# Second nucleus step: a sixth ScalarE halving for the first tile of each pair, VectorE's first probe on the second tile alone

## The diff under test

ScalarE makes a sixth round for the first tile of each pair that it searches. VectorE's first probe of such a pair then takes the second tile alone. The interval of the first tile is 7.5 octaves, that of the second stays at 7.56, and step factors come from small constant tiles instead of immediates. The diff, cut to its core:

```diff
@@ -1559,6 +1559,7 @@
     NEARLY = 1.0 - 2.0 ** -17
     RANGE = 7.56 * float(np.log(2.0))
     MIDDLE = RANGE - 1e-5
+    RANGES = (7.5 * float(np.log(2.0)), RANGE)
     HOPS_FIRST = 10
     HOPS_AFTER = (3, 3, 1, 3, 3, 3, 3, 3)
     room = Room(nc, k.after_keys)
@@ -1573,8 +1574,10 @@
     unused = room.take("n1_unused", [P, N], F8)
     largest8 = room.take("n1_largest8", [P, PAIR, TOP], F32)
     sums8 = room.take("n1_sums8", [P, PAIR, TOP], F32)
-    ones = room.take("n1_ones", [P, 3], F32)
-    minus_one, all_N, start_w = [ones[:, n:n + 1] for n in range(3)]
+    ones = room.take("n1_ones", [P, 8], F32)
+    minus_one, all_N = [ones[:, n:n + 1] for n in range(2)]
+    start_w = ones[:, 2:4]
+    sinhs, coshs = ones[:, 4:6], ones[:, 6:8]
 
     found = room.take("n1_found", [P, 7, 2, PAIR], F32)
     w, minus_theta, signs, excess, least, want, way = [found[:, n, :, :] for n in range(7)]
@@ -1617,6 +1620,10 @@
 
         return first_hop[t // PAIR] + t
 
+    def rounds(t):
+
+        return ROUNDS + (t >= PAIR and t % PAIR == 0)
+
     first_hop_outs = {hop_out(m) for m in range(NT)}
 
     def stored_before(o):
@@ -1784,7 +1791,7 @@
                 return what[:, t // PAIR % 2, t % PAIR:t % PAIR + 1]
 
             def scale(t, r):
-                return start_w if r == 0 else col(t, w)
+                return start_w[:, t % PAIR:t % PAIR + 1] if r == 0 else col(t, w)
 
             def count_above(t, r):
 
@@ -1812,14 +1819,14 @@
                 act.wait_ge(act_steps, ch.n)
                 ch.link(nc.scalar.activation(col(t, least), col(t, signs), ACT.Identity, bias=col(t, least)))
                 ch.link(nc.scalar.activation(col(t, way), col(t, excess), ACT.Sign, bias=col(t, least), scale=2.0))
-                move = -RANGE / 2.0 ** (r + 1)
+                move = -RANGES[t % PAIR] / 2.0 ** (r + 1)
                 if r == 0:
-                    ch.link(nc.scalar.activation(col(t, minus_theta), col(t, way), ACT.Copy, bias=MIDDLE, scale=move))
+                    ch.link(nc.scalar.activation(col(t, minus_theta), col(t, way), ACT.Copy, bias=RANGES[t % PAIR] - 1e-5, scale=move))
                 else:
                     ch.link(nc.scalar.activation(col(t, minus_theta), col(t, way), ACT.Identity,
                                                  bias=col(t, minus_theta), scale=move))
                 last = nc.scalar.activation(col(t, w), col(t, minus_theta), ACT.Exp)
-                if r < ROUNDS - 1:
+                if r < rounds(t) - 1:
                     ch.link(last)
                 else:
                     last.then_inc(searched, 1)
@@ -1890,6 +1897,10 @@
             for r in range(ROUNDS):
                 round_of(1, r)
                 copy_hop(r)
+            expect(PAIR, ROUNDS)
+            count_above(PAIR, ROUNDS)
+            add_above(PAIR, ROUNDS)
+            decide(PAIR, ROUNDS)
             for m in range(ROUNDS, HOPS_FIRST):
                 copy_hop(m)
             for p in range(NP):
@@ -1939,8 +1950,12 @@
                         add_above(two, r - 1)
                         decide(two, r - 1)
                         copy_hops(hops, r - 3, r - 2)
+                    expect(one, ROUNDS)
+                    count_above(one, ROUNDS)
+                    add_above(one, ROUNDS)
                     expect(two, ROUNDS - 1)
                     count_above(two, ROUNDS - 1)
+                    decide(one, ROUNDS)
                     add_above(two, ROUNDS - 1)
                     decide(two, ROUNDS - 1)
                     copy_hops(hops, ROUNDS - 3, len(hops))
@@ -1997,22 +2012,24 @@
                 nc.vector.tensor_scalar(nu.minus_top[:, t:t + 1], nu.top[:, t:t + 1], -1.0, None,
                                         ALU.mult).then_inc(top_ready, 1)
 
-            def probe(p):
+            def probe(p, tiles=range(PAIR)):
 
 
                 goal = nu.goal[:, p * PAIR:(p + 1) * PAIR]
-                for a, out in enumerate((nu.tie[:], nu.rank[:, 2:N + 2])):
+                for a in tiles:
+                    out = (nu.tie[:], nu.rank[:, 2:N + 2])[a]
                     ch.add(nc.vector.scalar_tensor_tensor(out, E[p % 2][a][:], mid[:, a:a + 1], E[p % 2][a][:],
                                                           ALU.is_ge, ALU.mult, accum_out=above[:, a:a + 1]))
                 dve.wait_ge(vec, ch.n)
                 ch.link(nc.vector.tensor_tensor(over, above, goal, ALU.is_ge))
 
-            def bit(p):
-
-                probe(p)
-                ch.link(nc.vector.scalar_tensor_tensor(tmp, over, -0.5, step, ALU.add, ALU.mult))
-                ch.add(nc.vector.tensor_scalar(step, step, 0.5, None, ALU.mult))
-                ch.link(nc.vector.tensor_tensor(mid, mid, tmp, ALU.add))
+            def bit(p, tiles=range(PAIR)):
+
+                probe(p, tiles)
+                at = slice(tiles[0], PAIR)
+                ch.link(nc.vector.scalar_tensor_tensor(tmp[:, at], over[:, at], -0.5, step[:, at], ALU.add, ALU.mult))
+                ch.add(nc.vector.tensor_scalar(step[:, at], step[:, at], 0.5, None, ALU.mult))
+                ch.link(nc.vector.tensor_tensor(mid[:, at], mid[:, at], tmp[:, at], ALU.add))
 
             def search_octaves(p):
 
@@ -2074,11 +2091,15 @@
                 else:
                     dve.wait_ge(searched, p * PAIR)
                     ch.link(nc.vector.reciprocal(mid, w[:, p % 2, :]))
-                width = RANGE / 2.0 ** ROUNDS
-                ch.link(nc.vector.tensor_scalar(step, mid, float(np.sinh(width)), None, ALU.mult))
-                ch.link(nc.vector.tensor_scalar(mid, mid, float(np.cosh(width)), None, ALU.mult))
+                if p == 0:
+                    width = RANGE / 2.0 ** ROUNDS
+                    ch.link(nc.vector.tensor_scalar(step, mid, float(np.sinh(width)), None, ALU.mult))
+                    ch.link(nc.vector.tensor_scalar(mid, mid, float(np.cosh(width)), None, ALU.mult))
+                else:
+                    ch.link(nc.vector.tensor_tensor(step, mid, sinhs, ALU.mult))
+                    ch.link(nc.vector.tensor_tensor(mid, mid, coshs, ALU.mult))
                 for n in range(BITS):
-                    bit(p)
+                    bit(p, range(1, PAIR) if p and n == 0 else range(PAIR))
                     if n == 1 and p and (p + 1) * PAIR + 1 < NT:
                         find_top((p + 1) * PAIR + 1)
                 look_inside(p)
@@ -2089,9 +2110,14 @@
                 settle(p * PAIR)
                 settle(p * PAIR + 1)
 
+            for a in range(PAIR):
+                width = RANGES[a] / 2.0 ** rounds(PAIR + a)
+                ch.add(nc.vector.memset(sinhs[:, a:a + 1], float(np.sinh(width))))
+                ch.link(nc.vector.memset(coshs[:, a:a + 1], float(np.cosh(width))))
             nc.vector.memset(minus_one, -1.0)
-            nc.vector.memset(all_N, float(N))
-            nc.vector.memset(start_w, float(np.exp(MIDDLE))).then_inc(consts_ready, 1)
+            for a in range(PAIR):
+                ch.link(nc.vector.memset(start_w[:, a:a + 1], float(np.exp(RANGES[a] - 1e-5))))
+            nc.vector.memset(all_N, float(N)).then_inc(consts_ready, 1)
             ch.link(nc.vector.memset(nu.rank[:, 0:2], 0.0))
             find_top(0)
             find_top(1, psL_second)
```

## The computation

```python
logits = Q @ W2 @ K.T / TAU                    # 2048 x 2048
order = jnp.argsort(-logits, axis=1)
vals = jnp.take_along_axis(logits, order, axis=1)
probs = jax.nn.softmax(vals, axis=1)
csum = jnp.cumsum(probs, axis=1)
k_i = jnp.sum(csum < P_TOP, axis=1) + 1        # P_TOP = 0.9
keep = jnp.arange(n)[None, :] < k_i[:, None]
...
return jax.nn.softmax(masked, axis=1)          # A
...
Xf = R @ Xf
Xa = A @ Xa
```

## Where the time went without the edit

| what | value |
|---|---|
| median of 3 runs | 2649.23 us (2648.21 to 2651.38) |
| profiled execution, its own time | 2651.47 us |
| its span in the trace | 2649.7 us |
| TensorE busy in the span | 2360.8 us (89%) |
| VectorE busy | 1691.8 us (64%) |
| ScalarE busy | 1235.7 us (47%) |
| from 1840 to 2280 us, VectorE / ScalarE busy per 40 us | 32.66 to 39.13 / 31.13 to 38.24 us |

### Its profile

The page is one execution under the profiler, slowest core; times in us unless marked ns, Lnnn a source line. Parts: engine busy times, 40 slices in busy tenths (PEclk is TensorE's granted clock), DMA queues, the critical chain, the costliest instruction groups (busy, mean ns, idle before and its releaser), DMA issues. The chain is left out here.

```text
span 2649.7 us, 31718 instructions
## 1 busy us (share of the span) xinstructions
PE 2360.8 (89%) x12496; PEld 1521.4 (57%) x12496; DVE 1691.8 (64%) x2379; ACT 1235.7 (47%) x1669; POOL 343.3 (13%) x249
## 2 busy tenths in 40 slices
PE   9789899999669997997999799899996999995898
PEld 4568799999337785544555355444443444442377
DVE  6830499997573334446665112799999999833845
ACT  5520699996241231212322111746898988410342
POOL 0000033333027100000000000152330000001100
PEclk9889999999889998998999899999997999997999
DMA  8140112220146113320000121111103000004512
GB/s 318 50 197 1 66 74 86 86 87 29 56 126 201 34 53 127 98 79 13 16 21 19 64 67 52 43 50 36 36 26 111 22 14 17 20 20 163 186 44 88
DMA packets 83550, 191.89 MB, mean 72 GB/s; under 512 B 11184, under 2 KB 15280, under 8 KB 79280
## 3 DMA queue, kind: packets, MB, share of 16 engines
q1 hardware_dynamic: 81088, 185.60, 20.2%
q10 hardware_dynamic: 2304, 4.20, 0.4%
HBM read 126.58 MB, written 63.18 MB: 72 GB/s over the span
## 5 line engine op out<-in xcount | busy, mean ns | idle before, releaser
L624 PE MATMUL hd_ps<-hd_V,hd_B 128*128 128x198 bf16 x4096 | 355.8, 249 | 14.1 <-DVE hd_B L568 8.5
L624 PEld LDWEIGHTS hd_ps<-hd_V,hd_B 128*128 128x128 fp8e4 x4096 | 353.8, 98 | 16.1 <-DMA hd_V<-values 5.9
L655 ACT ACTIVATE hd_B<-s1b,steep_s 128x2048 fp8e4<-128x2048 f32 x174 | 331.0, 1989 | 13.6 <-PE hd_ps L624 13.6
L1714 PE MATMUL n_banks<-X,AT 128*128 128x512 bf16 x1536 | 336.8, 379 | 0.0
L1735 PE MATMUL n_banks<-X,n_WT 128*128 128x512 f32 x512 | 255.2, 651 | 32.4 <-ACT n_WT L1832 32.4
L1714 PEld LDWEIGHTS n_banks<-X,AT 128*128 128x128 fp8e4 x1536 | 150.4, 98 | 181.6 <-issue 0.7
L1429 PE MATMUL n_banks<-X,n_WT 128*128 128x512 f32 x512 | 230.7, 599 | 7.0 <-ACT n_WT L1468 7.0
L583 DVE TENSOR_SCALAR hd_B<-s1b,minus_s 128x2048 fp8e4<-128x2048 f32 x82 | 149.1, 1881 | 137.6 <-PEq L2308 137.6
L493 PE MATMUL lo_ps<-lo_V,AT 128*128 128x264 bf16 x1536 | 182.9, 282 | 25.1 <-ACT C L485 12.9
L1735 PEld LDWEIGHTS n_banks<-X,n_WT 128*128 128x128 f32 x512 | 103.0, 209 | 151.5 <-issue 130.9
L825 PE MATMUL l_ps<-l_X,l_slots 128*128 128x512 f32 x768 | 178.9, 396 | 6.6 <-DVE l_X L818 6.6
(11 more groups left out here) (268 smaller groups left out, 3557.1 us busy)
## 6 DMA issues: line engine op xcount, KB each, us to landing
raw<-in_adjT SPq DMA_DIRECT2D x16, 1024.0 KB, 6.2
s1b<-s_rows SPq DMA_DIRECT2D x16, 1024.0 KB, 6.5
ns_raw<-in_adj SPq DMA_DIRECT2D x64, 256.0 KB, 3.0
values<-lo_V SPq DMA_DIRECT2D x16, 792.0 KB, 11.5
hd_V<-values SPq DMA_DIRECT2D x16, 792.0 KB, 4.5
l_rows<-x SPq DMA_DIRECT2D x32, 256.0 KB, 2.7
hop_parts<-n_parts SPq DMA_DIRECT2D x16, 384.0 KB, 2.6
X<-hop_parts SPq DMA_DIRECT2D x1, 6144.0 KB, 19.1
```

The costliest lines, as they stand in the source:

```text
L624: return nc.tensor.matmul(ps[q][:, i % QT // 2, (i % 2) * PARTS * BOTH:(i % 2 + 1) * PARTS * BOTH], B[h % 2][:, j, i * P:(i + 1) * P], V[h ...
L655: last = nc.scalar.activation(B[h % 2][:, j, :], s1b[h % 2][:], ACT.Sigmoid, bias=gat.steep_s2[:, j, h:h + 1], scale=STEEP, saturate=False)
L1714: last = nc.tensor.matmul(out, k.AT[:, j, node * P:(node + 1) * P], k.X3[:, j, n, :], start=False, stop=m >= NT and j == NT - 1 and n == P ...
```

## A guess before measuring

ScalarE's searches were taken to bound the second nucleus step: six rounds of 6.1 us add 36.6 us, one probe back leaves 34, and 3 off for a hop wait and better clock gives 31 us, 2680 us, range 2668 to 2690.

## Timing with the edit

Slower: a run takes 0.79% more time than it did.

| | before | after |
|---|---|---|
| median | 2648.72 us (4 runs) | 2669.74 us (4 runs, 2667.9 to 2673.54) |
| span of the profiled execution | 2649.7 us | 2671.7 us |
| VectorE busy | 1691.8 us | 1671.2 us |
| ScalarE busy | 1235.7 us | 1274.1 us |

The ratio is 1.0079, 95% interval 1.0064 to 1.0094: the kernel is slower by 21 us. VectorE lost 20.6 us of work and ScalarE gained 38.4 us.

The account below looks back on a forecast made before the run.

Parts of the forecast that it names:

- ScalarE ends last, VectorE's probes only lengthen its wait.: Second nucleus step: ScalarE's search ends last, VectorE waits up to 5.06 us; all saved probes but one only lengthen that wait.
- 6.1 us per pair, six full passes, 36.6 us; pair 1's round is free.: ScalarE's added round costs 6.1 us in pairs 2 to 7, 36.6 us in all; pair 1's falls into hop waits.
- ScalarE's idle time in a pass is only the handshake with TensorE inside the apply: Within a pass: this idle time moves along with a late ScalarE and takes up none of the added round.
- One probe comes back in the last pair: VectorE's last pair starts when the last search ends and TensorE waits for it, so one 2.5 us probe is saved.
- 3 us off for a wait for a hop and a better clock.: Deduction of 3 us for a hop wait in the third pass and a somewhat better clock after longer pauses.
- The other side, VectorE as the limit, 2632 us.: Rival: VectorE limits every pass, seven 2.5 us probes come off, 2632 us; faster by over 0.2% was given 0.04.

## Afterwards

### Why the prediction came out as it did

The forecast was 2680 us in a range of 2668 to 2690, slower with a chance of 0.93. The kernel went from 2648.7 to 2669.7 us. The direction holds; the rise was 21 us and not 31, and the result lies 1.7 us inside the lower end of the range.

**The main cause.** ScalarE sets the length of each pass of the second nucleus step. (In a pass ScalarE searches one pair of 128-row tiles, VectorE finishes the pair before it, and TensorE applies the weights of the pair before that one, tile by tile, and then runs tiles of `adj @ X`, the hops.) The sixth round stands in ScalarE's order ahead of the next pass's exponential and weight copies, and those hold up VectorE's next pair and TensorE's next apply. Between the second tile's result and the next pass, ScalarE's stretch grew from 37.2 to 43.2 us in the last three of the six full passes, and by 31.3 us in all six. With the round kept and VectorE's probe put back the kernel took 2672.1 us; with VectorE's saving alone (five rounds on ScalarE, VectorE's first probe on the second tile only) it took 2642.8 us; with the round's two sums made twice it took 2701.5 us, and that stretch grew by another 4.5 to 4.7 us in each of the five passes compared. The cost of the round arrives in full wherever ScalarE had no wait to give.

**"ScalarE ends last, VectorE's probes only lengthen its wait."** Right: VectorE's wait for searches went from 8.8 to 47.5 us, and with the probe put back it was 38.8 us at nearly the same time for the kernel.

**"6.1 us per pair, six full passes, 36.6 us; pair 1's round is free."** The price of a round was right: 6.0 us in the last three passes. From the phase's first exponential to the first pass both traces have 134.95 us, so pair 1's round cost nothing. The sum over the passes was too large: ScalarE's long stretches grew by 31.3 us, with 5.8, 4.8 and 2.6 us in the first three. The step that failed is the one that ScalarE's idle time in a pass is only the handshake with TensorE inside the apply, which "takes up nothing". ScalarE did have waits that took up part of it: 2.74 us for a hop in the third pass, and 0.90 and 0.66 us for VectorE's weights ahead of the exponentials that open the third and fourth passes. In the third pass, 3.4 us of 6.0 were taken up.

**"One probe comes back in the last pair", 2.5 us.** It was 2.3 us (70.2 to 67.9 us), and 2.6 between the changed kernel and the one with the probe put back (70.5 us). The 2.45 us of the forecast was a mean over 53 probes, whose median is 2.35.

**"3 us off for a wait for a hop and a better clock."** This is the term of the sum that was mis-sized; 4.9 us came from waits in the long stretch, 0.4 us from a round that cost 6.04 us and not 6.1, 5.3 us from the applies of the six passes, and 2.6 us from the last apply. Together that is 13.2 us where 3 were taken off. The applies of the passes shrank because TensorE ran them at another clock. Before the change, eight weighing instructions at the second tile took 5.37 us in five of the six passes, and 3.67 us only in the fourth, which followed a 19.43 us pause. After it they took 3.67 us in the fifth and sixth passes too, behind pauses of 9.99 and 9.87 us. The granted clock of the 8 us around the second tile was 0.79 before and 1.00 after in the fifth pass. Ahead of the last apply TensorE had paused for 3.45 us and began at 1.2 GHz (granted clock 0.50), the first eight weighing instructions in 5.77 us; after the change it paused for 0.43 us, and they took 3.67 us. That pause shrank with VectorE's last pair: with the probe put back it was 3.11 us, the clock was 0.50 again, and the apply took 34.0 us in place of 32.7. The Trainium skill, "TensorE: Matmul & The Clock Gate", Part 1, says the gate sets the clock "based on how busy the PE has been recently" and its table has two states, 1.2 and 2.4 GHz. The windows agree on the two: 0.50 at the start of the last apply before and 1.00 after, with values between them where a window of the trace holds both. The forecast expected the better clock "after longer pauses", and that cause isn't shown. The applies of the six passes were 5.3 us shorter than before the change in the changed kernel and 5.5 with the probe put back, but 7.1 us shorter with VectorE's saving alone, where TensorE's waits for ScalarE's copies were no longer than 4.2 us, as before the change, and only 1.3 us shorter with the round's sums made twice, where they reached 14.9. For the clock in the six passes the right sign was luck.

**The other side, VectorE as the limit, 2632 us.** With VectorE's saving alone the median was 6.2 us below before and not 17, and ScalarE's long stretches were within 1.4 us of before. Single executions reached 2634 us, but the profiled one did so by the applies (7.1 us), by the last pair and apply (4.8 us), and by 5.3 us ahead of and behind the stretch from the first pass to the last copied result.

**What stays open.** Nine matmuls in TensorE's pause, whose results are thrown away, brought the changed kernel to 2663.9 us, and the first eight weighing instructions to 3.70 us from 6.36 in the second pass. But in the last of the six filled pauses they took 5.40 us, and the low clock at the second tile came back in the last three passes and was gone in the first three, one of which has no filler. Which pass has it differs between kernels. It differs between executions too: the apply of the first pass, up to the second tile's copied result, took 42.0 us in the changed kernel and 38.6 with the nine matmuls, which are not in that pass. What decides it stays open. The 5.3 us are thus a reading of two traces, not a fixed property of the change.

### What to carry to other kernels

Where three engines are all over 85% busy in a stage (here TensorE 87%, VectorE 94% and ScalarE 87% from 1840 to 2280 us before the change), the one to spare is the one that the others are seen waiting for at the hand-over; moving 2.5 us off an engine that waits and 6 us onto the one that it waits for costs the 6, less the waits that it had. Price such a move pass by pass: subtract every wait that the lengthened engine has in the same stretch, also the ones that occur in one pass only, and don't carry one pass's figure to all. When the added work lengthens TensorE's pauses, read its granted clock in the stretches behind them, in more than one pass, before the sum is closed.

### What the runs showed of the hardware

- Behind a longer pause of TensorE the second tile can have less low-clock time and not more: in the fifth and sixth passes, with pauses of 2.05 and 4.15 us ahead of the first tile, the second tile's eight instructions took 5.37 us before the change, and with 9.99 and 9.87 us they took 3.67 after it. It isn't a rule of the pause's length: in the changed kernel with the probe put back a pause of 8.55 us in the second pass went with 5.37 us and one of 8.73 us in the fifth with 3.67; with the sums made twice, pauses of 14.02 and 14.68 us in the fourth and fifth passes went with 5.37 and 5.33 us, and one of 14.86 us in the sixth with 3.67 us.
- TensorE kept busy through most of the pause kept its full clock at the first tile in five of six passes: in the second the granted clock was 1.00 where it had been 0.52, and eight instructions took 3.70 us where they had taken 6.36. In the sixth case, 2.29 us after the filler, they took 5.40 us, and the clock was 0.50 from 2294 to 2296 us. With fifteen matmuls, which filled the pause to its end, they took 3.60 us in all six.
- A float32 matmul with 512 columns is two instructions of 0.43 us each at the full clock: 15 of them took 13.04 us, 9 took 7.89 us.
